# A fused transformer layer on 8 cores: V weights as f32 on ScalarE's queue, stores behind the loads of x, engine orders changed

## The chip, the cores and the metric

The kernel runs on the 8 cores of one Trainium2 chip. Each core has TensorE (PE), VectorE (DVE), ScalarE (ACT), GpSimd (POOL), SyncE (SP) and 16 DMA engines. Each core computes one of the eight sequences; the cores don't talk to one another. The metric is the device time of the slowest core, in microseconds (us).

## The reference

```python
xn = _layernorm(x, axis=-1)                  # x: (8, 2048, 1024) f32
Q, K, V = xn @ Wq.T + bq, xn @ Wk.T + bk, xn @ Wv.T + bv     # 16 heads of 64
scores = where(mask, Q K^T / 8, -1e9)        # 128 keys back, key 0 for all, row 0 sees all
attn = (softmax(scores) @ V) @ Wo.T + bo
shared = silu(xn @ Sg) * (xn @ Su) @ Sd      # 2048 wide
routed = sum over 2 experts of w_e * (silu(xn @ Wg[e]) * (xn @ Wu[e]) @ Wd[e])   # w: top 1 by a router
out = x + attn + routed + shared
```

The layer norm has no weights. The first stage of the kernel makes it, transposes its result, and multiplies it with half of Wv, with the router and with Wq and Wk of the first pair of heads.

## The kernel before

A core has 2048 rows of x: 16 tiles (`NT`) of 128 rows by 1024 columns. The program has stages in this order: the opening described here, attention over 8 pairs of heads with other products filled in between, the shared FFN, and the routed FFN over tokens gathered by expert. Each engine has its own program, a list in fixed order; semaphores tie them together.

In the opening, every tile goes through the same steps:

- SP loads it as f32 into one of four buffers `stx` (L1201; the first tile L1193). Before tile n it waits for the normalised tile n-4 and stores that as bf16 in DRAM (`keep_xn`, L1196), for the gather of the routed stage. A tile is 512 KB in, 256 KB out.
- VectorE makes its statistics (`stats`, L634, L635, L637). ScalarE makes 1/sqrt(var + eps) as a logarithm and an exponential (`rstd`, L921, L924). VectorE makes the shift (`shift`, L643). ScalarE applies both (`apply`, L932) and writes one of four bf16 buffers `xnb`.
- TensorE transposes the tile in eight pieces into one of two PSUM banks (`transposes`, L299); ScalarE copies it to `xnT` (`xnt_evac`, L937).
- TensorE multiplies it with the first half of Wv (`first_v`, L312, eight matmuls of 512 columns) into one of three banks, and with the router's weights (L318). VectorE adds bv and writes V (`first_v_evac`, L647).
- After every fourth tile TensorE makes a q group and a k group of 512 rows (`fill`, L338, 16 matmuls). VectorE takes them out of PSUM (L667, L683). For the first it also copies one column each (L678, L692).

TensorE's order is transposes(n+1), first_v(n), and the groups after n = 3, 7, 11, 15. Router constants (`router_weights`, L622 to L627) are made on VectorE between the statistics of tiles 1 and 2, from `cst`, which ScalarE's queue loads first (L957). POOL's queue loads the identity, both pieces of the first half of Wv (L1041, cast to bf16 by the DMA), and Wq and Wk of pair 0 (L1036). It then clears parts of V tile by tile, loads further weights at tiles 9, 11 and 13, and clears `E0` and `V0` when all stores have landed. L1163 is POOL's addition of bo to x, in a late stage. Attention starts with the first scores at L393.

Of the kernel before, what the change touches and what calls it, by code (L numbers as in the profile page):

```python
# [5 lines left out]
F32 = mybir.dt.float32  # L6
# [14 lines left out]
NPT = 4  # L21
NST = 16 * NP
# [78 lines left out]
def emit(nc, known):  # L101
# [58 lines left out]
    stx = [part(hTr, 4096 * i, [D], F32) for i in range(3)] + [part(e3, 0, [D], F32)]  # L160
    xnb = [part(hTr, 12288 + 2048 * i, [D]) for i in range(2)] + [part(e3, 4096 + 2048 * i, [D]) for i in range(2)]
# [64 lines left out]
    x_in = [signal(f"x_in{i}") for i in range(4)]  # L226
    wv_in = [signal(f"wv_in{i}") for i in range(3)]
# [5 lines left out]
    bv_in, bo_in = signal("bv_in"), signal("bo_in")  # L233
# [10 lines left out]
    set_pool, set_vec = signal("set_pool"), signal("set_vec")  # L244
    ln_vec, ln_act, ln_mm = signal("ln_vec"), signal("ln_act"), signal("ln_mm")
# [45 lines left out]
    def tensor_program(pe):  # L291
        def transposes(nt):
# [5 lines left out]
            for td in range(8):  # L298
                mm = pe.transpose(pbT[nt % 2][:, 128 * td:128 * (td + 1)], xnb[nt % 4][:, 128 * td:128 * (td + 1)],  # L299
                                  ident[:])  # L300
            mm.then_inc(ln_mm.sem, ln_mm.tick("xnT", nt))

        def first_v(nt):
            pe.wait_ge(ln_act.sem, ln_act.at("xnT", nt))
            if nt == 0:
                pe.wait_ge(wv_in[0].sem, 16)
            if nt >= 3:
                pe.wait_ge(v_vec.sem, v_vec.at(nt - 3))
            for td in range(8):
                if nt == 0 and td == 4:  # L310
                    pe.wait_ge(wv_in[2].sem, 16)
# [10 lines left out]
        def fill(key, i, last):  # L322
# [17 lines left out]
            elif key[0] == "v":  # L340
                nt = key[1]
                if nt == 0 and i == 0:
                    pe.wait_ge(wv_in[1].sem, 16)
# [272 lines left out]
    def vector_program(v):  # L616
# [12 lines left out]
        def stats(nt):  # L629
            st = stat[:, nt % 4, :]  # L630
            v.wait_ge(x_in[nt % 4].sem, 16 * (nt // 4 + 1))
            if nt >= 4:
                v.wait_ge(ln_act.sem, ln_act.at("xn", nt - 4))
            v.bn_stats(st[:, 0:6], stx[nt % 4][:, 0:512])  # L634
            v.bn_stats(st[:, 6:12], stx[nt % 4][:, 512:1024]).then_inc(ln_vec.sem, ln_vec.tick("bn", nt))  # L635
# [27 lines left out]
        def fill_evac(key):  # L663
# [121 lines left out]
        def normalize(c):  # L785
# [3 lines left out]
            v.wait_ge(den_act.sem, den_act.at("rec", c))  # L789
            v.tensor_mul(aTh[it // 4][0:64, it % 4, 256 * cc:256 * (cc + 1)], bank[0:64, 0:256], R[0:64, :])  # L790
# [512 lines left out]
```

## Time and profile before

| | us |
|---|---|
| median of 3 timed runs | 1118.94 |
| lowest and highest of them | 1085.85, 1236.37 |
| profiled execution | 1079.09 |
| its span, slowest core (7) | 1077.5 |
| spans of the 8 cores | 1071.6 to 1077.5 |
| mean granted TensorE clock of the cores | 0.990 to 0.994 |

The span goes from the first to the last instruction of the slowest core; the execution's own time has what lies around it as well. All rows in this document are of core 7. Instructions are named by engine and line; `out<-in` are the names of tiles without buffer numbers (`hT`, `e` and `a` are regions that hold several tiles in turn; `pb` is PSUM). What stands in brackets behind an instruction is the idle time of its engine ahead of it and what ended that.

### The profile page before, as it was taken

How to read it: one execution, taken by the hardware profiler on the slowest of the kernel's cores; microseconds unless marked ns; L12 is line 12 of the kernel's file. 1: busy time of each engine (PE TensorE's matmuls, PEld its weight loads, DVE VectorE, ACT ScalarE, POOL GpSimd, SP SyncE). 2: the span in 40 equal slices, each digit the busy share in tenths (PEclk: the TensorE clock that was granted, in tenths of full speed). 3: DMA queues.
4: the chain of work that ended last, by engine and by line, in shares of the span. 5: the costliest groups of instructions: out<-in, count | busy, mean ns of one | idle time of the engine just before them, and what ended most of it. 6: DMA issues, size and time to landing. Idle time of an engine off the chain costs nothing.

```text
span 1077.5 us, 19333 instructions; the slowest of 8 cores (1071.6 to 1077.5 us)
## 1 busy us (share of the span) xinstructions
PE 1036.2 (96%) x6883; PEld 601.9 (56%) x6883; DVE 437.2 (41%) x832; ACT 363.6 (34%) x686; POOL 276.6 (26%) x296
## 2 busy tenths in 40 slices
PE   3889999999999999999999999999999999999994
PEld 1444454555554444444444444688888888844442
DVE  2755766688742221122111111355554544533331
ACT  3755666688741111111011100022222222244251
POOL 1114335664310000010243332010001000067653
PEclk9899999999999999999999999999999999999997
DMA  9671112343019832210343464155465534078532
GB/s 224 208 187 23 20 21 11 14 57 62 1 50 166 137 58 40 40 20 1 108 134 117 141 151 133 59 108 89 90 119 102 89 68 79 4 179 191 185 108 89
DMA packets 34060, 99.22 MB, mean 92 GB/s; under 512 B 8112, under 2 KB 8112, under 8 KB 31280
## 3 DMA queue, kind: packets, MB, share of 16 engines
q0 software_dynamic: 17216, 67.47, 32.1%
q1 hardware_dynamic: 16464, 29.93, 8.6%
q8 instruction: 59, 0.97, 0.4%
q10 hardware_dynamic: 288, 0.58, 0.2%
q14 instruction: 33, 0.27, 0.1%
HBM read 124.99 MB, written 22.05 MB: 136 GB/s over the span
## 4 chain that ended last, share of the span: by engine, by line
PE 92%; DMA 3%; DVE 2%; issue 1%; ACT 1%; DVEq 0%; POOL 0%; SPq 0%; ACTq 0%; POOLq 0%
PE pb L595 12%; PE pb L558 12%; PE pb L568 12%; PE pb L489 10%; PE pb L525 10%; PE pb L338 10%; PE pb L500 9%; PE pb L522 5%; DMA hT<-x 3%; PE pb L344 3%; PE pb L393 2%; PE pb L312 1%; PE pb L414 1%; PE pb L350 1%; PE pb L426 1%
## 5 line engine op out<-in xcount | busy, mean ns | idle before, releaser
L558 PE MATMUL pb<-xr,e 128*128 128x256 bf16 x1008 | 133.6, 273 | 0.9 <-DVE e L868 0.9
L568 PE MATMUL pb<-xr,e 128*128 128x256 bf16 x1008 | 133.6, 273 | 0.0
L338 PE MATMUL pb<-xr,e 128*128 128x512 bf16 x512 | 130.2, 380 | 1.7 <-DVE e L667 1.7
L1016 ACT ACTIVATE hT<-pb 128x256 bf16<-128x256 f32 x126 | 48.4, 384 | 228.1 <-PE pb L558 228.1
L489 PE MATMUL pb<-xr,gur 128*128 128x512 bf16 x512 | 119.8, 379 | 0.5 <-DVE e L700 0.5
L525 PE MATMUL pb<-e,hT 128*128 128x512 bf16 x512 | 115.7, 379 | 0.0
L500 PE MATMUL pb<-xr,gur 128*128 128x512 bf16 x448 | 105.8, 379 | 0.0
L558 PEld LDWEIGHTS pb<-xr,e 128*128 128x128 bf16 x1008 | 98.5, 98 | 12.7 <-issue 1.1
L568 PEld LDWEIGHTS pb<-xr,e 128*128 128x128 bf16 x1008 | 98.6, 98 | 11.4
L1072 POOL TENSOR_TENSOR misc<-misc 128x512 bf16<-128x512 bf16 x64 | 74.2, 1159 | 117.2 <-ACT misc L986 117.1
L835 DVE TENSOR_TENSOR hT<-hT,pb 128x512 bf16<-128x512 bf16 x56 | 38.5, 687 | 151.3 <-PE pb L500 151.3
L875 DVE TENSOR_TENSOR hT<-hT,pb 128x256 bf16<-128x256 bf16 x126 | 53.0, 421 | 104.2 <-PE pb L568 104.2
L1007 ACT ACTIVATE hT<-pb 128x512 bf16<-128x512 f32 x64 | 38.1, 598 | 167.9 <-PE pb L489 167.9
L595 PE MATMUL pb<-xr,hT 128*128 128x512 bf16 x392 | 89.2, 379 | 0.0
L525 PEld LDWEIGHTS pb<-e,hT 128*128 128x128 bf16 x512 | 50.1, 98 | 60.4
L489 PEld LDWEIGHTS pb<-xr,gur 128*128 128x128 bf16 x512 | 49.9, 98 | 60.6 <-issue 0.9
L842 DVE TENSOR_TENSOR misc<-pb,misc 128x512 f32<-128x512 f32 x32 | 22.1, 692 | 151.8 <-PE pb L525 129.4
L868 DVE COPY e<-e 128x2048 bf16 x112 | 76.6, 686 | 2.9 <-issue 2.6
L986 ACT ACTIVATE misc<-pb 128x512 bf16<-128x512 f32 (+1 forms) x128 | 67.6, 580 | 21.1 <-PE pb L393 20.5
L500 PEld LDWEIGHTS pb<-xr,gur 128*128 128x128 bf16 x448 | 43.8, 98 | 52.9
L338 PEld LDWEIGHTS pb<-xr,e 128*128 128x128 bf16 x512 | 45.4, 98 | 49.8 <-issue 11.1
L1028 ACT COPY xr<-e 128x4096 bf16 x14 | 50.3, 3606 | 64.4 <-PE pb L595 52.8
(153 smaller groups left out, 1282.6 us busy)
## 6 DMA issues: line engine op xcount, KB each, us to landing
e<-GUr POOLq DMA_DIRECT2D x16, 1024.0 KB, 10.1
gur<-GUs POOLq DMA_DIRECT2D x16, 512.0 KB, 7.0
misc<-x SPq DMA_DIRECT2D x32, 256.0 KB, 3.1
z<-misc SPq DMA_DIRECT2D x32, 256.0 KB, 2.0
hT<-x SPq DMA_DIRECT2D x12, 512.0 KB, 7.1
e<-Wqk POOLq DMA_DIRECT2D x8, 512.0 KB, 7.4
e<-Ds POOLq DMA_DIRECT2D x2, 2048.0 KB, 21.4
e<-Dr POOLq DMA_DIRECT2D x8, 512.0 KB, 10.5
```

Source lines behind the costliest of these rows:

```text
L338: mm = pe.matmul(bank[:], wqk[it % 2][:, 0 if kind == "q" else 1, i, :], xnT[:, i, 512 * n:512 * (n + 1)], start=(i == 0), stop=(i == 7))
L489: mm = pe.matmul(pb[GB[k % 4]][:], gu[f % 4][:, 0, td, :], xnT[:, td, 512 * n:512 * (n + 1)], start=(td == 0), stop=(td == 7))
L500: mm = pe.matmul(pb[UB[k % 4]][:], gu[f % 4][:, 1, td, :], xnT[:, td, 512 * n:512 * (n + 1)], start=(td == 0), stop=(td == 7))
L522: pe.matmul(bank[:], aTh[it // 4][:, it % 4, 128 * nt:128 * (nt + 1)], wo[dh][:, it, :], start=(it == 0), stop=False)
L525: mm = pe.matmul(bank[:], hT[:, f, 128 * nt:128 * (nt + 1)], wd[dh][:, f, :], start=False, stop=(f == 15))
L558: mm = pe.matmul(pb[GB[n % 4]][:, 0:GSLOTS], wts[:, 0, td, :], xs(td, GSLOTS * g, GSLOTS * (g + 1)), start=(td == 0), stop=(td == 7))
L568: mm = pe.matmul(pb[UB[n % 4]][:, 0:GSLOTS], wts[:, 1, td, :], xs(td, GSLOTS * g, GSLOTS * (g + 1)), start=(td == 0), stop=(td == 7))
L595: mm = pe.matmul(bank[:], hr[f][:, 128 * t:128 * (t + 1)], w, start=(f == 0), stop=(f == 15))
L868: v.tensor_copy(sel[d % 4], raw[f % 2][:, bass.ds(pick[i + 1], 2048)]).then_inc(sel_vec.sem, sel_vec.tick(d))
L875: v.tensor_mul(hk, hk, pb[UB[n % 4]][:, 0:GSLOTS]).then_inc(ru_vec.sem, ru_vec.tick(n))
L986: s.activation(pt[i % NPT][:, 0:n], pb[i % 2][:, 0:n], AF.Exp, scale=0.125).then_inc(exp_act.sem, exp_act.tick(i))
L1072: g.tensor_mul(P[:, 0:n], P[:, 0:n], mask[:, 0 if i % 16 == 1 else 1, 0:n]).then_inc(msk_pool.sem, msk_pool.tick(i))
```

## The change

- ScalarE's queue loads the first half of Wv as f32 in four pieces of 512 KB, ahead of the constants. POOL converts each to bf16 and only then issues the load of Wq and Wk of pair 0. TensorE waits for the conversions piece by piece.
- `stx` has five buffers, `xnb` sixteen (in `a0`, `gur` and `hT`). SP issues all loads of x, and behind them the sixteen stores. Waits for the stores move: the first eight are waited for by the first `normalize` of attention, which writes `a0`; the others by POOL ahead of the first loads into `gur`. POOL clears `E0` as soon as tile 15 is normalised.
- VectorE's loop is now evacuation of V(n-1), shift(n+2), stats(n+3); it was stats, shift, evacuation. ScalarE's is now copy(n), apply(n+2), rstd(n+3); it was copy, rstd, apply.
- bv is loaded in two halves, the second at tile 12 on ScalarE's queue.

The diff, cut to its core (what is left out: declarations of semaphores, buffer indices, waits for the halves of bv):

```diff
@@ -157,8 +158,10 @@
     aTh = [part(a0, 0, [4, T]), part(a1, 0, [4, T])]
     wv = [part(a1, 8192 * ih, [8, 512]) for ih in range(2)]
     hT = part(hTr, 0, [16, T])
-    stx = [part(hTr, 4096 * i, [D], F32) for i in range(3)] + [part(e3, 0, [D], F32)]
-    xnb = [part(hTr, 12288 + 2048 * i, [D]) for i in range(2)] + [part(e3, 4096 + 2048 * i, [D]) for i in range(2)]
+    stx = [part(hTr, 4096 * i, [D], F32) for i in range(3)] + [part(e3, 4096 * i, [D], F32) for i in range(2)]
+    xnb = [part(a0, 2048 * i, [D]) for i in range(8)] + [part(gur, 4096 + 2048 * i, [D]) for i in range(6)] + [
+        part(hTr, 12288 + 2048 * i, [D]) for i in range(2)]
+    wvf = [part(a1, 8192 + 4096 * i, [1024], F32) for i in range(2)] + [part(e1, 4096 * i, [1024], F32) for i in range(2)]
     V = part(hTr, 16384, [NT, VR])
     vones = part(hTr, 16384, [NT * VR // 2], F32).rearrange("p (k a b) -> p k a b", k=NT, a=3 * NP)
     Qp = [part(e0, 0, [T]), part(e1, 0, [T])]
...
@@ -296,19 +300,17 @@
             if nt >= 2:
                 pe.wait_ge(ln_act.sem, ln_act.at("xnT", nt - 2))
             for td in range(8):
-                mm = pe.transpose(pbT[nt % 2][:, 128 * td:128 * (td + 1)], xnb[nt % 4][:, 128 * td:128 * (td + 1)],
+                mm = pe.transpose(pbT[nt % 2][:, 128 * td:128 * (td + 1)], xnb[nt][:, 128 * td:128 * (td + 1)],
                                   ident[:])
             mm.then_inc(ln_mm.sem, ln_mm.tick("xnT", nt))
 
         def first_v(nt):
             pe.wait_ge(ln_act.sem, ln_act.at("xnT", nt))
-            if nt == 0:
-                pe.wait_ge(wv_in[0].sem, 16)
             if nt >= 3:
                 pe.wait_ge(v_vec.sem, v_vec.at(nt - 3))
             for td in range(8):
-                if nt == 0 and td == 4:
-                    pe.wait_ge(wv_in[2].sem, 16)
+                if nt == 0 and td % 2 == 0:
+                    pe.wait_ge(wv_pool.sem, wv_pool.at(td // 2))
                 mm = pe.matmul(pb[nt % 3][:], xnT[:, td, 128 * nt:128 * (nt + 1)], wv[0][:, td, :],
                                start=(td == 0), stop=(td == 7))
             mm.then_inc(v_mm.sem, v_mm.tick(nt))
...
@@ -628,11 +630,11 @@
 
         def stats(nt):
             st = stat[:, nt % 4, :]
-            v.wait_ge(x_in[nt % 4].sem, 16 * (nt // 4 + 1))
+            v.wait_ge(x_in[nt % NX].sem, 16 * (nt // NX + 1))
             if nt >= 4:
                 v.wait_ge(ln_act.sem, ln_act.at("xn", nt - 4))
-            v.bn_stats(st[:, 0:6], stx[nt % 4][:, 0:512])
-            v.bn_stats(st[:, 6:12], stx[nt % 4][:, 512:1024]).then_inc(ln_vec.sem, ln_vec.tick("bn", nt))
+            v.bn_stats(st[:, 0:6], stx[nt % NX][:, 0:512])
+            v.bn_stats(st[:, 6:12], stx[nt % NX][:, 512:1024]).then_inc(ln_vec.sem, ln_vec.tick("bn", nt))
             v.wait_ge(ln_vec.sem, ln_vec.at("bn", nt))
             v.bn_aggr(st[:, 12:14], st[:, 0:12]).then_inc(ln_vec.sem, ln_vec.tick("var", nt))
...
@@ -718,12 +722,12 @@
         router_weights()
         stats(2)
         for nt in range(NT):
+            if nt >= 1:
+                first_v_evac(nt - 1)
+            if nt + 2 < NT:
+                shift(nt + 2)
             if nt + 3 < NT:
                 stats(nt + 3)
-            if nt + 2 < NT:
-                shift(nt + 2)
-            if nt >= 1:
-                first_v_evac(nt - 1)
         first_v_evac(NT - 1)
         v.tensor_copy(padi, cst[:, 41:77]).then_inc(set_vec.sem, set_vec.tick("padi"))
...
@@ -787,6 +791,9 @@
             bank = chunk_bank(c)
             R = rec[c % 2]
             v.wait_ge(den_act.sem, den_act.at("rec", c))
+            if c == 0:
+                v.wait_ge(xn_out[0].sem, 64)
+                v.wait_ge(xn_out[1].sem, 64)
             v.tensor_mul(aTh[it // 4][0:64, it % 4, 256 * cc:256 * (cc + 1)], bank[0:64, 0:256], R[0:64, :])
             v.tensor_mul(aTh[it // 4][64:128, it % 4, 256 * cc:256 * (cc + 1)], bank[64:128, 256:512], R[64:128, :]).then_inc(
                 nrm_vec.sem, nrm_vec.tick(c))
...
@@ -926,10 +933,7 @@
         def apply(nt):
             st = stat[:, nt % 4, :]
             s.wait_ge(ln_vec.sem, ln_vec.at("shift", nt))
-            if nt >= 4:
-                s.wait_ge(ln_mm.sem, ln_mm.at("xnT", nt - 4))
-                s.wait_ge(xn_out[nt % 4].sem, 16 * (nt // 4))
-            s.activation(xnb[nt % 4], stx[nt % 4], AF.Identity, bias=st[:, 15:16], scale=st[:, 14:15]).then_inc(
+            s.activation(xnb[nt], stx[nt % NX], AF.Identity, bias=st[:, 15:16], scale=st[:, 14:15]).then_inc(
                 ln_act.sem, ln_act.tick("xn", nt))
 
         def xnt_evac(nt):
...
@@ -954,21 +958,25 @@
                 s.activation(P0[:, :, 2 * it:2 * it + 2], fill_bank(key)[:, 0:32].rearrange("p (a b) -> p a b", a=16),
                              AF.Exp, scale=0.125).then_inc(fill_act.sem, fill_act.tick(*key))
 
+        for i in range(4):
+            s.dma_start(out=wvf[i], in_=dWv[0, :, 1024 * i:1024 * i + 1024]).then_inc(wvf_in[i].sem, 16)
         s.dma_start(out=cst[:], in_=dcst).then_inc(cst_in.sem, 16)
         s.wait_ge(set_vec.sem, set_vec.at("kons"))
         s.activation(lnd[0][:, 0:1], kons[:, 0:1], AF.Ln)
         rstd(0)
         apply(0)
-        s.dma_start(out=bvb, in_=dbv.broadcast_to([128, D])).then_inc(bv_in.sem, 16)
+        s.dma_start(out=bvb[:, 0:512], in_=dbv[:, 0:512].broadcast_to([128, 512])).then_inc(bv_in[0].sem, 16)
         rstd(1)
         apply(1)
         rstd(2)
         for nt in range(NT):
             xnt_evac(nt)
+            if nt + 2 < NT:
+                apply(nt + 2)
             if nt + 3 < NT:
                 rstd(nt + 3)
-            if nt + 2 < NT:
-                apply(nt + 2)
+            if nt == 12:
+                s.dma_start(out=bvb[:, 512:1024], in_=dbv[:, 512:1024].broadcast_to([128, 512])).then_inc(bv_in[1].sem, 16)
 
         def den_rec(c):
             bank = chunk_bank(c)
...
@@ -1037,9 +1045,10 @@
                 wqk_in[it % 2].sem, 16)
 
         g.dma_start(out=ident[:], in_=dident).then_inc(ident_in.sem, 16)
-        for half in range(2):
-            g.dma_start(out=wv[0].rearrange("p t d -> p (t d)")[:, 2048 * half:2048 * half + 2048],
-                        in_=dWv[0, :, 2048 * half:2048 * half + 2048]).then_inc(wv_in[2 * half].sem, 16)
+        for i in range(4):
+            g.wait_ge(wvf_in[i].sem, 16)
+            g.tensor_copy(wv[0][:, 2 * i:2 * i + 2, :], wvf[i].rearrange("p (t d) -> p t d", t=2)).then_inc(
+                wv_pool.sem, wv_pool.tick(i))
         load_wqk(0)
         for nt in range(NT):
             g.wait_ge(ln_act.sem, ln_act.at("xn", nt))
...
@@ -1055,11 +1064,10 @@
             if nt == 11:
                 g.dma_start(out=mask.rearrange("p a b -> p (a b)"), in_=dmask).then_inc(mask_in.sem, 16)
             if nt == 13:
-                g.dma_start(out=wv[1].rearrange("p t d -> p (t d)"), in_=dWv[1]).then_inc(wv_in[1].sem, 16)
+                g.wait_ge(wv_pool.sem, wv_pool.at(3))
+                g.dma_start(out=wv[1].rearrange("p t d -> p (t d)"), in_=dWv[1]).then_inc(wv_in.sem, 16)
         v_set.then_inc(set_pool.sem, set_pool.tick("V"))
-        g.wait_ge(ln_mm.sem, ln_mm.at("xnT", NT - 1))
-        for i in range(4):
-            g.wait_ge(xn_out[i].sem, 64)
+        g.wait_ge(ln_act.sem, ln_act.at("xn", NT - 1))
         for i in range(2):
             g.memset(E0[i], 0.0).then_inc(set_pool.sem, set_pool.tick("E0", i))
         g.dma_start(out=tri, in_=dtri).then_inc(tri_in.sem, 16)
...
@@ -1133,6 +1141,8 @@
             if i % 16 == 4 and i >= 16 * 5 and i < 16 * 7:
                 if i // 16 == 5:
                     g.wait_ge(fill_vec.sem, fill_vec.at("v", NT - 1))
+                    g.wait_ge(xn_out[2].sem, 64)
+                    g.wait_ge(xn_out[3].sem, 64)
                 load_gu(2 * (i // 16 - 5))
                 load_gu(2 * (i // 16 - 5) + 1)
             if on_pool(i):
...
@@ -1190,17 +1200,16 @@
 
 
     def sync_program(sy):
-        sy.dma_start(out=stx[0], in_=dx[0:128, :]).then_inc(x_in[0].sem, 16)
-        def keep_xn(nt):
+        def load_tile(nt):
+            if nt >= NX:
+                sy.wait_ge(ln_act.sem, ln_act.at("xn", nt - NX))
+            sy.dma_start(out=stx[nt % NX], in_=dx[128 * nt:128 * (nt + 1), :]).then_inc(x_in[nt % NX].sem, 16)
+
+        for nt in range(NT):
+            load_tile(nt)
+        for nt in range(NT):
             sy.wait_ge(ln_act.sem, ln_act.at("xn", nt))
-            sy.dma_start(out=dxn[128 * nt:128 * (nt + 1), :], in_=xnb[nt % 4]).then_inc(xn_out[nt % 4].sem, 16)
-
-        for nt in range(1, NT):
-            if nt >= 4:
-                keep_xn(nt - 4)
-            sy.dma_start(out=stx[nt % 4], in_=dx[128 * nt:128 * (nt + 1), :]).then_inc(x_in[nt % 4].sem, 16)
-        for nt in range(NT - 4, NT):
-            keep_xn(nt)
+            sy.dma_start(out=dxn[128 * nt:128 * (nt + 1), :], in_=xnb[nt]).then_inc(xn_out[nt // 4].sem, 16)
         sy.wait_ge(set_vec.sem, set_vec.at("padi"))
         sy.dma_start(out=dslot.rearrange("(p s) c -> p (s c)", p=128), in_=padi).then_inc(pad_out.sem, 16)
         sy.wait_ge(set_pool.sem, set_pool.at("V0"))
```

VectorE, from the evacuation of V of tile 3 and of the first q and k groups on; `stat` are the statistics, `Q0z` and `K0z` the single columns. Before:

```order
L647 TENSOR_TENSOR hT<-pb,gur 128x4x2x64
L667 TENSOR_SCALAR e<-pb,cst_s 128x512
L678 COPY Q0z<-e 64x1 x2
L683 TENSOR_SCALAR e<-pb,cst_s 128x512
L692 COPY K0z<-e 64x1 x2
L634 BN_STATS stat<-hT 128x6
L635 BN_STATS stat<-hT 128x6
L637 BN_AGGR stat<-stat 128x2
L643 SCALAR_TENSOR_TENSOR stat<-stat 128x1
L647 TENSOR_TENSOR hT<-pb,gur 128x4x2x64
```

With the change:

```order
L649 TENSOR_TENSOR hT<-pb,gur 128x4x2x64
L669 TENSOR_SCALAR e<-pb,cst_s 128x512
L680 COPY Q0z<-e 64x1 x2
L685 TENSOR_SCALAR e<-pb,cst_s 128x512
L694 COPY K0z<-e 64x1 x2
L645 SCALAR_TENSOR_TENSOR stat<-stat 128x1
L636 BN_STATS stat<-hT 128x6
L637 BN_STATS stat<-hT 128x6
L639 BN_AGGR stat<-stat 128x2
L649 TENSOR_TENSOR hT<-pb,gur 128x4x2x64
```

The statistics (L634 to L637, now L636 to L639) stood ahead of the next tile's evacuation L647; now the shift comes ahead of the statistics, and both behind the evacuations.

ScalarE from its start to the copy (L937, now L941) of the second tile. Before:

```order
L957 DMA cst_s<-cst 128x114
L959 ACTIVATE misc<-kons 128x1
...
L921 ACTIVATE stat<-stat,kons 128x1
L924 ACTIVATE stat<-stat 128x1
L937 COPY xr<-pb 128x8x128
L921 ACTIVATE stat<-stat,kons 128x1
L924 ACTIVATE stat<-stat 128x1
L932 ACTIVATE e<-hT,stat 128x1024
L937 COPY xr<-pb 128x8x128
```

With the change:

```order
L962 DMA a<-Wv 128x1024 x2
L962 DMA e<-Wv 128x1024 x2
L963 DMA cst_s<-cst 128x114
L965 ACTIVATE misc<-kons 128x1
...
L928 ACTIVATE stat<-stat,kons 128x1
L931 ACTIVATE stat<-stat 128x1
L941 COPY xr<-pb 128x8x128
L936 ACTIVATE a<-hT,stat 128x1024
L928 ACTIVATE stat<-stat,kons 128x1
L931 ACTIVATE stat<-stat 128x1
L941 COPY xr<-pb 128x8x128
```

Four loads of Wv stand ahead of the constants, and in the loop the apply (L932, now L936) has moved from behind the logarithm and exponential (L921, L924, now L928, L931) to ahead of them.

## Rows read from the trace of the kernel before

**Rows 1.** The page, busy time of the engines.

```profile
PE 1036.2 (96%) x6883; PEld 601.9 (56%) x6883; DVE 437.2 (41%) x832; ACT 363.6 (34%) x686; POOL 276.6 (26%) x296
```

**Rows 2.** Chain of waits, 0 to 120 us: start, us, what.

```profile
11.15 15.23 DMA hT<-x
...
81.98 3.48 PE pb L338 x16
```

**Rows 3.** Stretches: PE, PEld, DVE, ACT, POOL busy us, TensorE clock, DMA share, GB/s.

```profile
3.00:6.00 3.00, 0.00 (x0) 0.00 (x0) 0.00 (x0) 0.06 (x1) 0.97 (x2) 1.00 0.83 234
18.00:21.00 3.00, 0.55 (x3) 0.09 (x2) 1.62 (x4) 0.25 (x1) 0.00 (x0) 1.00 1.08 203
24.00:27.00 3.00, 2.51 (x16) 1.09 (x14) 0.46 (x1) 0.00 (x0) 0.00 (x0) 1.00 1.04 382
30.00:33.00 3.00, 2.79 (x13) 1.57 (x14) 2.64 (x8) 2.91 (x5) 0.62 (x2) 0.50 0.73 202
45.00:48.00 3.00, 2.29 (x24) 1.37 (x23) 2.90 (x7) 2.91 (x5) 0.31 (x1) 1.00 0.37 104
```

**Rows 4.** Order in time, opening: start, us, engine, line, operation.

```profile
11.79 0.16 DVE L622 TENSOR_TENSOR thr<-cst_s 128x1 f32<-128x1 f32 x1
...
13.19 0.69 DVE L634 BATCH_NORM_STATS2 stat<-hT 128x6 f32<-128x512 f32 x1 [0.61 <-DMA hT<-x]
...
14.88 0.29 ACT L921 ACTIVATE stat<-stat,kons 128x1 f32<-128x1 f32 x1 [1.70 <-DVE stat L637]
...
15.38 0.99 ACT L937 COPY xr<-pb 128x1024 bf16<-128x1024 bf16 x1
...
16.62 0.59 PE L312 MATMUL pb<-a,xr 128*128 128x512 bf16 x1 [2.29 <-ACT xr L937]
```

**Rows 5.** Order in time, 31 to 43 us.

```profile
31.02 3.62 PE L312 MATMUL pb<-a,xr 128*128 128x512 bf16 x8
...
34.69 0.96 PE L299 MATMUL pb<-ident_s,hT 128*128 128x128 bf16 x8
...
35.48 1.89 PE L312 MATMUL pb<-a,xr 128*128 128x512 bf16 x8
...
37.41 3.61 PE L338 MATMUL pb<-xr,e 128*128 128x512 bf16 x16
...
41.14 0.75 DVE L683 TENSOR_SCALAR e<-pb,cst_s 128x512 bf16<-128x512 f32 x1 [0.49 <-PE pb L338]
...
42.41 0.69 DVE L634 BATCH_NORM_STATS2 stat<-hT 128x6 f32<-128x512 f32 x1
```

**Rows 6.** Order in time, 46 to 50 us.

```profile
46.23 0.16 DVE L643 SCALAR_TENSOR_TENSOR stat<-stat 128x1 f32<-128x1 f32 x1
46.33 0.69 DVE L647 TENSOR_TENSOR hT<-pb,gur 128x512 bf16<-128x512 f32 x1
...
46.94 0.69 DVE L634 BATCH_NORM_STATS2 stat<-hT 128x6 f32<-128x512 f32 x1
...
47.07 1.89 PE L312 MATMUL pb<-a,xr 128*128 128x512 bf16 x8 [0.29 <-DVE hT L647]
...
47.30 1.24 ACT L932 ACTIVATE hT<-hT,stat 128x1024 bf16<-128x1024 f32 x1
...
49.06 0.69 DVE L647 TENSOR_TENSOR hT<-pb,gur 128x512 bf16<-128x512 f32 x1 [0.41 <-PE pb L312]
```

**Rows 7.** Lines L957 (constants), L1196 (stores), L1201 (loads of x), one by one.

```profile
L957 ACTq DMA_DIRECT2D cst_s<-cst x1: 414/414/414, 1.1 to 1.1; - x1
...
DMA to landing us min/median/max: 5.8/5.8/5.8
...
DMA to landing us min/median/max: 2.3/4.2/13.6
...
DMA to landing us min/median/max: 4.1/7.1/16.5
```

**Rows 8.** Groups of instructions on POOL: count, busy us, mean ns, idle before.

```profile
L1163 POOL TENSOR_TENSOR misc<-misc 128x512 f32<-128x512 f32 x32 | 40.6, 1270 | 56.8 <-DMA misc<-x 56.3
```

More of the change, by code:

```diff
@@ L21 @@
 NPT = 4
+NX = 5
 NST = 16 * NP
@@ L225, in emit @@
     ident_in, mask_in = signal("ident_in"), signal("mask_in")
-    x_in = [signal(f"x_in{i}") for i in range(4)]
-    wv_in = [signal(f"wv_in{i}") for i in range(3)]
+    x_in = [signal(f"x_in{i}") for i in range(NX)]
+    wvf_in, wv_in = [signal(f"wvf_in{i}") for i in range(4)], signal("wv_in")
     wqk_in = [signal(f"wqk_in{i}") for i in range(2)]
@@ L232, in emit @@
     wd_in = [signal(f"wd_in{i}") for i in range(2)]
-    bv_in, bo_in = signal("bv_in"), signal("bo_in")
+    bv_in, bo_in = [signal("bv_in0"), signal("bv_in1")], signal("bo_in")
     xr_in = [signal("xr_in0"), signal("xr_in1")]
@@ L244, in emit @@
     set_pool, set_vec = signal("set_pool"), signal("set_vec")
+    wv_pool = signal("wv_pool")
     ln_vec, ln_act, ln_mm = signal("ln_vec"), signal("ln_act"), signal("ln_mm")
@@ L342, in fill @@
                 if nt == 0 and i == 0:
-                    pe.wait_ge(wv_in[1].sem, 16)
+                    pe.wait_ge(wv_in.sem, 16)
                 mm = pe.matmul(bank[:], xnT[:, i, 128 * nt:128 * (nt + 1)], wv[1][:, i, :],
@@ L695, in fill_evac @@
                 v.wait_ge(fill_mm.sem, fill_mm.at(*key))
+                if key[1] == 0:
+                    v.wait_ge(bv_in[1].sem, 16)
                 v_evac(key[1], 1, fill_bank(key)).then_inc(fill_vec.sem, fill_vec.tick(*key))
@@ L707, in first_v_evac @@
             if nt == 0:
-                v.wait_ge(bv_in.sem, 16)
+                v.wait_ge(bv_in[0].sem, 16)
             v_evac(nt, 0, pb[nt % 3]).then_inc(v_vec.sem, v_vec.tick(nt))
```

## The prediction

> **What bounds the kernel now.** I read four views in this order. First the page's busy times: TensorE works 96% of the span [rows 1], so the only idle time that can be won back is some 40 us, and the question is where it lies. The chain of waits answers that: it runs through TensorE alone from 81.98 us on, and in front of that through loads of tiles of x, the longest from 11.15 us for 15.23 [rows 2]. The change touches this opening stage and hardly anything behind it. Its last TensorE work is the pair of q and k groups that starts at 81.98 and takes 3.48, so the stage ends at 85.46 us; I forecast that end and move the rest of the span with it. Third, the table of stretches shows why x is late: with three queues loading, the DMA engines are full (share 1.08, 203 GB/s between 18 and 21 us); with x alone they move 382 GB/s [rows 3]. After the stop for x the TensorE clock is granted at 0.50, 1.2 GHz, in the stretch from 30 us [rows 3]. Fourth, the order in time gives the distances between dependent instructions [rows 4 to 6], which I use below as a ruler.
>
> **The change part by part.**
>
> *Loads and stores.* Sixteen stores of 256 KB leave the front of the stage and go behind the loads of x. The loads no longer wait for them, have five buffers, and tile n+5 waits only for the normalising of tile n. The whole of x then runs ahead. A load takes 4.1 us at best, 7.1 in the median [rows 7], and five tiles in the new loop take over 15 us, so I cost waits for x behind the fifth tile at nothing; without that cover each late tile would cost its full delay. The stores land later, but normalising of attention and the loads into `gur` that wait for them come after 90 us, and their 4.2 MB are 11 us at 382 GB/s. Wqk for pair 0 is issued after the fourth conversion on POOL, near 17 us, and is first needed at 32: hidden. The second half of bv costs ScalarE one issue, hidden too. On SP the initial table of slots and the rows of V0 stand behind all sixteen stores; they wait for work at the end of the stage anyway.
>
> *The constants.* They were the first DMA of ScalarE's queue and landed after 5.8 us [rows 7]. Now 2 MB of V weights go ahead of them on that queue, and SP's five tiles compete. How a queue with work ahead behaves is shown by the stores now: one of 256 KB behind a load of x took up to 13.6 us to land, 4.2 in the median [rows 7]. The Trainium skill, DMA: Bandwidth & Descriptors, section Queues, rings and completion order, says that on each DMA engine descriptors of one queue are consumed in order, while the engine goes round between queues by packets; by that rule the constants come last. If they could pass the weights, they would land at about 7 us as before, and V(0) would come up to 3 us earlier, when its weights are there. The trace agrees with the order (13.6 us). So ahead of or with the constants go four tiles of x and four pieces of weights, 8 x 0.524 MB, and 0.09 MB of small ones: 4.28 MB. Between 3 and 6 us the start gives 234 GB/s, 0.70 MB; I take the other 3.58 MB at 382 GB/s, 9.4 us: landing at 15.4 us. Bounds: 6.9 us, where they land now (1.1 + 5.8), and, at 234 GB/s throughout, 21.3 us.
>
> *Why that matters.* VectorE executes the router's constants before the statistics of tile 2. From the first of these operations to free it is 13.19 - 0.61 - 11.79 = 0.79; from the statistics to ScalarE's logarithm 1.69; to the copy of the transposed tile 0.50; to TensorE's first V matmul 1.24 [rows 4]. V(0) starts at 15.4 + 4.22 = 19.6 us. Before, it started at 16.6 and stopped for its second half of weights; x for tile 4 was then the later wait (11.15 + 15.23 = 26.4 [rows 2]), and this is what the change takes away.
>
> *Conversion on POOL.* Not in the trace. The nearest row is POOL's f32 addition, which reads 1024 values per partition in 1.27 us [rows 8], as much as a copy of 1024; I take that. The bounds are nothing and 2.54, two such additions. The fourth piece lands with tile 3 near 15.3 and is ready by 17.9 at the latest, against a use after 19.6: hidden.
>
> *The engine orders.* This part works against the other. Until now VectorE made the statistics and the shift ahead, and only then took V out of PSUM; ScalarE's next apply waited for nothing from TensorE. Now V's evacuation stands first, then shift, then statistics. From V(n) to its evacuation 1.99 (47.07 to 49.06), to the shift 0.61 (46.33 to 46.94), shift to statistics 0.10, statistics to logarithm 1.69, logarithm to the copy 0.50, copy to V(n+2) 1.24 [rows 4, 6]. The loop is 6.13 us for two tiles; TensorE alone needs 1.93 for V and about 0.40 for the transposes (half the 0.79 they took at the low clock), 2.33 a tile [rows 5]. Worse is the stretch after each q and k group. VectorE is held for the group's second evacuation (3.73 after the group's start, then 1.27 until free [rows 5]), and only then come shift, statistics, logarithm and ScalarE's copy: 0.10 + 1.69 + 0.50 + 1.24 = 3.53. V(n+2) starts 8.53 us behind the group's start. (1.27 has two small copies in it which only the first group makes; for the others it is a little high.)
>
> **The sum.** V(0) runs at the low clock, 3.67 to the transposes and 0.79 for those [rows 5]: V(1) at 24.1. One loop: V(3) at 30.2, first group at 32.1. Each of the next two rounds, a group and four tiles, is 8.53 + 6.13 + 1.93 = 16.6: 48.7 and 65.3. In the last four no statistics are left, so after 8.53 TensorE sets the pace: + 2.33 + 1.93 + 1.93 = 14.7, last group at 80.0, end 83.5 against 85.46. That is 1.9 us less. The first group comes 5.3 us earlier than now (37.41), and the loops give 3.4 of them back. The profiled execution lasted 1079.09 us (span 1077.5); the sum gives **1077.2**. The three timed runs were 1085.85 to 1236.37 with median 1118.94; my sum is made against the profiled one, at the low end, and says nothing about what lifted the others.
>
> A rule of the skill speaks against half of the change: the same page, section Issuing engines are not separate DMA queues, says that starting DMAs from several engines only saves the time of starting them. First the rows: one queue alone keeps the DMA engines at 1.04, three queues at 1.08 [rows 3]. The trace agrees, and I gave the new queue no rate of its own. If it had one, the 2.19 MB of ScalarE's queue would be in at 6 + 1.49 / 0.382 = 9.9 us, the constants 5.5 us earlier than in the sum.
>
> **The rivals.**
>
> *The loads decide, the order does not.* For it: the chain names x three times. Against it: the distances above leave ScalarE no slack. Then a tile costs what ScalarE works on it, 0.99 for the copy, 1.24 for the apply and 0.50 for logarithm and exponential [rows 4, 6], 2.73, and four tiles and a group 14.4: 32.1 + 3 x 14.4 + 3.5 = 78.8, so 6.7 us less, **1072.4**. At best TensorE sets the pace, 4 x 2.33 + 3.48 = 12.8 a round: 74.0, **1067.6**.
>
> *The constants come late.* Slower than before: every us past 15.4 is a us at V(0), and from 17.3 on the change costs time. At 21.3 the end is 89.4, **1083.0**. For it: the queues at 1.08 move less than one alone. Against: those 203 GB/s count half-width results of a converting load.
>
> *The clock falls again.* In the new loop TensorE idles over a fifth of the time. It fell to 0.50 after the stop before 30 us. A V at the low clock costs 3.67 - 1.93 = 1.74 more, a group its 3.48 again; a spell that catches one group and two V costs 7.0: end 90.5, **1084**. If it stayed low throughout, three rounds and the last group would cost 24.5, **1102**. Against: between 45 and 48 us TensorE was busy for 2.29 of 3.00, and the clock was granted in full [rows 3].
>
> *It does not do what it says.* If loads of weights crowd out x (or POOL is slow with them), the opening is as late as now and only the slower loops remain: first group at 37.4, end 88.8, **1082.4**.
>
> **How the numbers follow.** Chances: forecast 0.48, loads decide 0.21, late constants 0.11, clock 0.12, no effect 0.08. Predicted time 1077.2. The low end is the best case of the first rival, 1067. At the top stand 1082 to 1084, and the timed runs may lie 7 us over the profiled one as the lowest of them did (1085.85 against 1079.09): 1093. Two per cent, about what a measurement of this kernel tells from no change, is 21.6 us; the best case gives half of that; at the other end only the clock low throughout passes it. I leave 0.03 for faster and 0.06 for slower, more there because several of the costs could come together.
>
> **What would show it.** In the new profile: the constants' landing at 15 to 16 us and VectorE's first router operation right behind it; V(0) at 19 to 20; no wait of VectorE for x after tile 4; the first q group at 32, the distances of the groups' starts 16.6, 16.6 and 14.7, against a mean of 14.9 now ((81.98 - 37.41) / 3); ScalarE's apply waiting for the shift and its logarithm for the statistics; the first scores at 84. The prediction is wrong if x still holds VectorE after 30 us, if the first two distances are 14, or if anything behind 90 us waits for the stores.

## The result

The kernel with the change takes 1086.65 us (median), the kernel before 1079.64, timed beside it: a ratio of 1.0062, 95% interval 1.0047 to 1.0076. The change makes it slower by 0.6%, some 7 us. Runs in which one half of the chip was disturbed (three of the 20 after, four of the 20 before, up to 1255.58 us) are left out of all medians and ratios here; with them the two medians are 1086.79 and 1079.77, and they are in the 1118.94 shown ahead of the prediction and in the 1081.75 that the expectation of e12 quotes.

The forecast was 1077.2, some 2 us faster. The time lies in my range and within 2%, but on the other side of no change.

**The chain of waits** (start, us, what), core 7, 0 to 100 us, answers to [rows 2]:

```profile
3.94 19.15 DMA cst_s<-cst
...
27.33 3.43 PE pb L314 x8
...
39.64 3.49 PE pb L340 x16
...
56.16 3.49 PE pb L340 x16
...
72.06 3.49 PE pb L340 x16
...
86.53 3.48 PE pb L340 x16
```

The loads of x are gone from the chain. In their place stands one DMA, the constants, issued at 3.94 us and landed at 23.1. On this core the groups start 16.5, 15.9 and 14.5 us apart, and the last ends at 90.0 where it ended at 85.46.

**The stretches** of core 7 (columns as in [rows 3]):

```profile
3.00:6.00 3.00, 0.00 (x0) 0.00 (x0) 0.00 (x0) 1.17 (x1) 0.00 (x0) 1.00 0.97 227
6.00:9.00 3.00, 0.00 (x0) 0.00 (x0) 0.07 (x1) 0.31 (x2) 0.00 (x0) 1.00 0.87 240
...
12.00:15.00 3.00, 1.01 (x8) 0.77 (x8) 1.60 (x4) 1.37 (x3) 1.04 (x1) 1.00 1.00 345
15.00:18.00 3.00, 1.01 (x8) 0.78 (x8) 0.06 (x1) 1.24 (x1) 1.04 (x1) 1.00 1.00 262
18.00:21.00 3.00, 0.00 (x0) 0.00 (x0) 0.00 (x0) 0.00 (x0) 0.30 (x1) 1.00 0.99 262
```

The DMA engines are nearly full (next to last number, 0.87 to 1.00 in these rows) but move 227 to 345 GB/s; between 18 and 21 us no engine but POOL has any work.

**In order of time**, core 7 (columns as in [rows 4]); the constants' wait, then the first group and what follows it:

```profile
20.70 1.04 POOL L1050 CAST a<-e 128x1024 bf16<-128x1024 f32 x1 [3.65 <-DMA e<-Wv]
...
23.18 0.16 DVE L624 TENSOR_TENSOR thr<-cst_s 128x1 f32<-128x1 f32 x1 [8.12 <-DMA cst_s<-cst]
...
25.59 0.29 ACT L928 ACTIVATE stat<-stat,kons 128x1 f32<-128x1 f32 x1 [9.20 <-DVE stat L639]
...
27.33 1.01 PE L314 MATMUL pb<-a,xr 128*128 128x512 bf16 x2 [9.78 <-ACT xr L941]
```

```profile
39.50 3.61 PE L340 MATMUL pb<-xr,e 128*128 128x512 bf16 x16
...
43.23 0.75 DVE L685 TENSOR_SCALAR e<-pb,cst_s 128x512 bf16<-128x512 f32 x1 [0.49 <-PE pb L340]
...
44.49 0.16 DVE L645 SCALAR_TENSOR_TENSOR stat<-stat 128x1 f32<-128x1 f32 x1
44.57 0.69 DVE L636 BATCH_NORM_STATS2 stat<-hT 128x6 f32<-128x512 f32 x1
44.75 1.24 ACT L936 ACTIVATE a<-hT,stat 128x1024 bf16<-128x1024 f32 x1 [3.99 <-DVE stat L645]
...
46.26 0.29 ACT L928 ACTIVATE stat<-stat,kons 128x1 f32<-128x1 f32 x1 [0.27 <-DVE stat L639]
...
46.75 0.99 ACT L941 COPY xr<-pb 128x1024 bf16<-128x1024 bf16 x1
...
47.99 1.89 PE L314 MATMUL pb<-a,xr 128*128 128x512 bf16 x8 [1.14 <-ACT xr L941]
```

VectorE idles 8.12 us for the constants with the statistics of tile 2 queued behind; TensorE's V(0) waits 9.78. In the second part V(5) starts at 47.99, 8.49 us after the group, by the path that the prediction follows: second evacuation, shift, statistics, logarithm, copy. ScalarE stands for 3.99 us for a shift that could have been made before the group.

**Core by core.** Over the eight cores of the profiled execution, the constants' first use is at 20.5 to 23.3 us (before 10.2 to 12.5), V(0) at 24.8 to 28.3 (14.9 to 17.7), the first scores at 89.6 to 91.5, mean 90.4 (78.6 to 85.4, mean 82.1). The opening became 8.3 us longer in the mean, the mean span 8.1. On core 7, the only one shown of before, the opening grew by 4.5: it was the latest of the eight.

The distances differ as well. The first is 16.5 or 16.6 us on cores 1, 3, 4 and 7, and 17.6 to 18.1 on cores 0, 2, 5 and 6; the third is 16.1 on cores 0 and 5 and 14.5 on the others. On the cores with the longer distances the granted clock fell behind the group. Core 5, its V(5) and two stretches:

```profile
46.38 3.46 PE L314 MATMUL pb<-a,xr 128*128 128x512 bf16 x8 [1.17 <-ACT xr L941]
```

```profile
45.00:48.00 3.00, 1.83 (x8) 0.62 (x6) 1.76 (x5) 2.91 (x6) 0.31 (x1) 0.70 0.60 175
48.00:51.00 3.00, 3.00 (x25) 1.55 (x24) 1.05 (x3) 0.86 (x2) 0.00 (x0) 0.73 0.59 175
```

This V took 3.46 us, where the same eight matmuls took 1.89 on core 7 (47.99 above), whose clock is 1.00 in all stretches of its opening.

### The profile page after: what moved, and what is told of

Its sections match the earlier page's. It is cut to its first block, busy times and chain, and to the rows that moved or that the text cites. A ratio compares the mean times of both kernels' runs of the same rounds, so it can differ in the third digit from the quotient of the medians.

```text
span 1084.6 us, 19335 instructions; the slowest of 8 cores (1081.9 to 1084.6 us)
## 1 busy us (share of the span) xinstructions
PE 1031.9 (95%) x6883; PEld 599.8 (55%) x6883; DVE 437.4 (40%) x832; ACT 363.1 (33%) x686; POOL 282.1 (26%) x298
## 4 chain that ended last, share of the span: by engine, by line
PE 89%; DMA 3%; DVE 3%; issue 2%; ACT 1%; DVEq 0%; POOL 0%; another core or an unknown queue 0%; ACTq 0%; POOLq 0%
PE pb L560 11%; PE pb L570 11%; PE pb L491 10%; PE pb L527 10%; PE pb L340 10%; PE pb L597 9%; PE pb L502 9%; PE pb L524 5%; PE pb L346 3%; DMA cst_s<-cst 2%; PE pb L395 2%; PE pb L314 2%; PE pb L416 1%; PE pb L352 1%; PE pb L428 1%
## 5 line engine op out<-in xcount | busy, mean ns | idle before, releaser
L560 PEld LDWEIGHTS pb<-xr,e 128*128 128x128 bf16 x1008 | 98.5, 98 | 12.7 <-issue 1.1
L570 PEld LDWEIGHTS pb<-xr,e 128*128 128x128 bf16 x1008 | 98.7, 98 | 11.4
L597 PE MATMUL pb<-xr,hT 128*128 128x512 bf16 x392 | 89.2, 379 | 0.0
## 6 DMA issues: line engine op xcount, KB each, us to landing
e<-GUr POOLq DMA_DIRECT2D x16, 1024.0 KB, 10.2
e<-Dr POOLq DMA_DIRECT2D x8, 512.0 KB, 12.4
```

The source lines that it names most:

```text
L560: mm = pe.matmul(pb[GB[n % 4]][:, 0:GSLOTS], wts[:, 0, td, :], xs(td, GSLOTS * g, GSLOTS * (g + 1)), start=(td == 0), stop=(td == 7))
L570: mm = pe.matmul(pb[UB[n % 4]][:, 0:GSLOTS], wts[:, 1, td, :], xs(td, GSLOTS * g, GSLOTS * (g + 1)), start=(td == 0), stop=(td == 7))
L597: mm = pe.matmul(bank[:], hr[f][:, 128 * t:128 * (t + 1)], w, start=(f == 0), stop=(f == 15))
```

## The experiments

Every version was profiled; each was timed beside the kernel before except e10, which ran once. "us" is the median of the n runs that count, the ratio is to the kernel before in the same comparison, whose median lay between 1079.6 and 1080.8, so that times of different comparisons are uncertain by about 1 us against each other. "V(0)" and "end" (the first scores) are means of the eight cores in the profile, "rest" is the mean span less that end.

| version | us | n | ratio, 95% interval | V(0) | end | rest |
|---|---|---|---|---|---|---|
| before | 1079.64 | 16 | | 16.1 | 82.1 | 992.8 |
| after | 1086.65 | 17 | 1.0047 to 1.0076 | 26.5 | 90.4 | 992.7 |
| e1 constants first | 1083.21 | 9 | 0.9997 to 1.0059 | 17.5 | 86.3 | 992.3 |
| e2 old orders | 1078.13 | 10 | 0.9966 to 1.0029 | 27.3 | 81.7 | 992.6 |
| e3 both | 1073.30 | 4 | 0.9906 to 0.9953 | 17.4 | 77.0 | 993.1 |
| e4 before, new orders | 1082.81 | 7 | 0.9989 to 1.0059 | 16.8 | 86.0 | 992.4 |
| e5 e3, ScalarE new | 1073.11 | 7 | 0.9932 to 0.9968 | 17.3 | 77.3 | 992.6 |
| e6 e3, VectorE new | 1090.31 | 3 | 1.0081 to 1.0121 | 17.4 | 95.2 | 992.3 |
| e7 e3, stores between | 1073.80 | 4 | 0.9922 to 0.9955 | 17.4 | 77.9 | 992.2 |
| e8 e3, Wv cast by DMA | 1074.80 | 4 | 0.9930 to 0.9964 | 16.9 | 77.3 | 993.9 |
| e9 e3, four buffers | 1078.18 | 7 | 0.9941 to 1.0025 | 17.4 | 76.7 | 999.5 |
| e10 after, tile 2 held back | 1084.75 | 1 | | 23.3 | 88.1 | 992.3 |
| e11 e3, tile 5 held back | 1075.04 | 4 | 0.9926 to 0.9961 | 17.3 | 77.6 | 992.9 |
| e12 e9 and e7 | 1077.86 | 10 | 0.9939 to 0.9996 | 17.4 | 79.3 | 993.9 |

The last column is what allows the opening to be read alone: the rest is the same within 1.7 us in all but e9. Each profile is of one execution, and in e3 (1076.89), e8, e11 and e12 (1086.15) it is the slowest of those counted, in e9 (1083.99) the second slowest.

**e1, e2, e3: the two suspects, apart and together.** My theory after the result: two terms act, the constants behind the weights and the engines' orders.

```diff
+        s.dma_start(out=cst[:], in_=dcst).then_inc(cst_in.sem, 16)
         for i in range(4):
             s.dma_start(out=wvf[i], in_=dWv[0, :, 1024 * i:1024 * i + 1024]).then_inc(wvf_in[i].sem, 16)
-        s.dma_start(out=cst[:], in_=dcst).then_inc(cst_in.sem, 16)
```

> Theory 'constants': the changed kernel lost its lead because the constants stand behind 2 MB of V weights on ScalarE's queue (landing 19.15 us after issue). With them first, V(0) is held only by tile 2 and the fourth conversion, near 19 to 22 us instead of 27.3; the opening of core 7 ends near 83 instead of 90.0, and the time is 1080, 7 less than the changed kernel (1086.8) and level with the one before (1079.8). Theory 'loads crowd' (rival: the f32 weights keep x and themselves late, the constants only came in together with them): V(0) moves by 2 us at most, time 1084 to 1087. The distances between the q and k groups stay 16 to 17 us in both.

e2 is the change with the loops of VectorE and ScalarE as they were, e3 has both edits:

```diff
-            if nt >= 1:
-                first_v_evac(nt - 1)
-            if nt + 2 < NT:
-                shift(nt + 2)
             if nt + 3 < NT:
                 stats(nt + 3)
+            if nt + 2 < NT:
+                shift(nt + 2)
+            if nt >= 1:
+                first_v_evac(nt - 1)
...
             xnt_evac(nt)
-            if nt + 2 < NT:
-                apply(nt + 2)
             if nt + 3 < NT:
                 rstd(nt + 3)
+            if nt + 2 < NT:
+                apply(nt + 2)
```

> All of the change but the orders: VectorE's and ScalarE's loops are those of before, the constants stay behind the weights. Theory 'orders cost' (the new loops give back what the loads gain): distances of the first two groups 14.2 and 13.7 instead of 16.7 and 15.9, opening ends near 82, time 1078.5. Rival 'orders are neutral' (the distances are set by something else, ScalarE's own work or the loads): distances stay near 16.5, time 1086 to 1087.

> Constants first and the old orders, everything else as changed. If both theories hold and their gains add: opening ends near 74 to 75, time near 1071, 8 to 9 less than before, 15 less than the changed kernel. If only the constants count: 1080. If only the orders count: 1078.5. If they don't add, because with V(0) early the loads of x become the bound: 1075 to 1078, with VectorE waiting for tiles 4 to 8.

Against the kernel with the change, e1 is 3.4 us faster, e2 8.5, e3 13.4 (ends of the opening: 4.1, 8.7 and 13.4 earlier): two costs that nearly add up, the orders the larger. e1 and e2 alone are not clear of the kernel before, whose ratio of 1 lies in their intervals; e3 is faster than both kernels, by less than if all had added up (1071 was expected): VectorE waits 1.4 to 3.8 us for x on its cores behind 20 us. In e2 the groups start 14.0, 13.4 and 12.5 apart on all eight cores, in after 16.5, 15.9 and 14.5 at best. e1 missed both of its theories' times: V(0) came earlier than expected and the end later.

In e1 the constants land 4.1 to 6.4 us after their issue and V(0) comes 9.0 us earlier, but the end only 4.1. What takes the other half shows in e3, core 1, in order of time:

```profile
17.97 2.72 PE L314 MATMUL pb<-a,xr 128*128 128x512 bf16 x6 [1.85 <-ACT xr L941]
...
22.95 1.04 POOL L1050 CAST a<-e 128x1024 bf16<-128x1024 f32 x1 [3.60 <-DMA e<-Wv]
...
24.14 1.01 PE L314 MATMUL pb<-a,xr 128*128 128x512 bf16 x2 [3.44 <-POOL a L1050]
```

V(0) begins at 17.97, takes three quarters of its weights and stops 3.44 us for the last, which lands at 22.9. On the eight cores of e3 this last conversion starts at 21.1 to 22.9 us. So the whole queue of ScalarE is late, not the constants alone. Even with the constants first the change as made ends its opening at 86.3, 4.2 us after the kernel before.

**e4: the orders alone.** The kernel before, with both loops in the order of the change: the diff of e2 read backwards, and nothing else.

> The kernel before with only the new orders of VectorE's and ScalarE's loops. Theory 'orders cost': distances of the groups near 16.8, 16.3 and 14.3 in place of 14.2, 17.6 and 12.7 (the wait for x in the second hides a part), opening longer by 3 to 5 us, time 1083 to 1085. Rival 'orders are neutral or help' (evacuating V first frees the PSUM bank earlier, for which TensorE is seen waiting 0.3 us): 1078 to 1080.

It has the distances 16.5 (17.8 to 18.0 on three cores, where the clock fell), 15.9 and 14.1, and its opening ends 3.9 us later in the mean than that of the kernel before (86.0 against 82.1). The orders lengthen the opening without any of the new loads; the time of the whole is 2 us above the kernel before in its own comparison (1080.78), but its interval reaches from 0.9989 to 1.0059.

**e5, e6: which of the two orders.** Each is e3 with one loop of the change.

> As e3_both (constants first, old orders), but ScalarE's loop keeps its new order: copy, apply, rstd. Theory 'VectorE's order is the cost' : the statistics still stand ahead of the evacuation, so ScalarE's logarithm finds them ready and its own order doesn't matter: group distances 14.0 to 14.4, time 1073 to 1074, as e3_both. Rival 'ScalarE's order is the cost' (apply ahead of the logarithm holds up the copy for TensorE): distances 16 and more, time 1080 to 1083.

> As e3_both, but VectorE's loop keeps its new order (evacuation, shift, statistics) while ScalarE's is the old one (copy, rstd, apply). Theory 'VectorE's order is the cost': the logarithm of tile n+3 now has to wait for statistics that stand behind an evacuation, and the apply of n+2 comes behind it, so the loop is longer than with both new: group distances 18 to 19, 18.6 and 15.4, opening ends near 90, time 1087 to 1090, slower than e1_const_first (1083.3). Rival 'ScalarE's order is the cost': as e3_both, 1073.

With VectorE's old order, ScalarE's is neutral (1073.11, distances 14.1, 13.5, 12.5); VectorE's is the cost. Alone it costs 17.0 us over e3, and with ScalarE's new order beside it (e1) 9.9, so next to a late VectorE ScalarE's new order saves 7.1. The distances of e6 are 19.8 to 20.9, 18.2 to 19.5 and 15.2 to 16.8, longer than expected. It costs more alone, since ScalarE's old order puts the logarithm, which waits for the late statistics, ahead of an apply that is ready. e6, core 2, in order of time behind the first group, and two of its stretches:

```profile
43.28 0.29 ACT L928 ACTIVATE stat<-stat,kons 128x1 f32<-128x1 f32 x1 [5.33 <-DVE stat L639]
...
43.77 1.23 ACT L936 ACTIVATE a<-hT,stat 128x1024 bf16<-128x1024 f32 x1
...
45.25 1.01 PE L303 MATMUL pb<-ident_s,a 128*128 128x128 bf16 x8 [2.77 <-ACT a L936]
```

```profile
42.00:45.00 3.00, 0.48 (x10) 0.28 (x8) 2.68 (x7) 1.63 (x4) 0.00 (x0) 1.00 0.00 0
45.00:48.00 3.00, 2.75 (x13) 1.52 (x14) 0.64 (x2) 2.91 (x5) 0.62 (x2) 0.51 0.56 165
```

TensorE, idle for most of 42 to 45 us, then runs at a granted clock of 0.51 (1.2 GHz). This is my clock rival, on every core of a version that stops TensorE longer than the change does. In after the waits behind the first group are 0.78 and 1.14 us on core 7, where the clock stays at 1.00, and 0.78 and 1.17 on core 5, where it falls to 0.70. With VectorE's old order (e2, e3, e5) it falls on no core between the first group and the end of the opening. So the falls are a part of what the orders cost. No run separates them; the excess of the longer distances over 16.5 and 14.5 makes 1.1 us in the mean of the eight cores (8.8 / 8), an estimate.

**e10: what sets the constants' landing.** The kernel with the change, in which SP holds the third tile of x back until the constants are in:

```diff
         for nt in range(NT):
+            if nt == 2:
+                sy.wait_ge(cst_in.sem, 16)
             load_tile(nt)
```

> The changed kernel, but SP asks for tile 2 only when the constants have landed; so two tiles of x and the four pieces of weights go ahead of them, 3.15 MB and 0.09 of small ones, where nine pieces and parts of tiles 5 and 6 did. If the constants' landing is set by the bytes ahead of them on all queues at about 280 GB/s: they land at 14 to 15 us in place of 20.5 to 23.3. If it is set by their own queue alone (2.19 MB in both cases): landing stays at 20 or later. The time is not the point: tile 2 itself now comes late, near 20 us; 1082 to 1086 as one look.

The landing fell from 17.2 to 19.2 us after the issue to 11.0 to 12.4, on all eight cores, and the first use from 20.5 to 23.3 to 14.4 to 16.5. The landings lie at 14.3 to 16.4 us, where 14 to 15 was expected. So the constants wait for the bytes of the other queue too, and not only for those ahead of them in their own. The rate hardly changed: 272 and 290 GB/s in these stretches of core 1, against 262 and 310 on the same core in after.

```profile
6.00:9.00 3.00, 0.00 (x0) 0.00 (x0) 0.02 (x1) 0.22 (x2) 0.00 (x0) 1.00 0.89 272
9.00:12.00 3.00, 0.00 (x0) 0.00 (x0) 1.64 (x4) 0.81 (x3) 1.03 (x1) 1.00 1.03 290
```

**e7, e8, e11: are the loads worth anything.** All are e3 with one edit. e7 puts the stores back between the loads (tile n's store ahead of the load of tile n+5), e8 has Wv on POOL's queue, cast by the DMA in two halves as in the kernel before, and e11 adds to SP's loop:

```diff
+            if nt == 5:
+                sy.wait_ge(wvf_in[3].sem, 16)
```

> As e3_both, but every store of a normalised tile stands ahead of the load that reuses its buffer, as in the kernel before (five buffers for x and sixteen for the result stay). If the stores took DMA time from the loads: the first group comes 2 to 4 us later and VectorE waits for tiles 5 to 8, time 1075 to 1078. If the loads run ahead anyway: same as e3_both within 1 us, 1073.

> As e3_both, but the first half of Wv comes as in the kernel before: two loads on POOL's queue, cast by the DMA, Wqk of pair 0 right behind them, no conversion on POOL. If the f32 route helps (Wqk's load out of the crowd, pieces of a quarter, even sharing with x): tile 4 comes near 25 instead of 21 us, the first group 2 to 3 us later, time 1075 to 1077. If the route is worth nothing, as the same bytes go through the same engines: 1073. If it hurts, since TensorE waits for the fourth conversion until 24 us: 1071 to 1072.

> As e3_both, but SP asks for tile 5 only when the fourth piece of weights has landed, so that tiles 5 and 6 don't share the DMA engines with it. The first V matmuls wait for the fourth conversion until 24 us in e3_both. If the bytes ahead set that landing: fourth conversion ends 1 to 2 us earlier, time 1072. If tile 5 is then late for VectorE: no gain or a loss of 1 to 2 us, 1073 to 1075.

None is told apart from e3 (1073.3): the medians lie 0.5 to 1.7 us above it, and all four intervals overlap. So the place of the stores and the f32 route are worth little here, 0.5 and 1.5 us by the medians of four runs. Holding tile 5 back brings the last conversion forward (start at 19.9 to 21.7 us, 21.1 to 22.9 in e3) and wins nothing: on two cores the first distance grows to 15.7.

**e9, e12: the fifth buffer.** `NX = 4`; e12 in addition has the stores between the loads.

> As e3_both, but four buffers for x instead of five: tile n+4 is loaded once tile n is normalised. Where does e3_both's gain of 7 us over the kernel before come from, now that neither the place of the stores nor the route of the weights gives it? Theory 'fifth buffer': with four, later tiles come late again as in the kernel before, first group 1 to 3 us later and a wait in the middle, time 1076 to 1080. Rival 'free result buffers' (sixteen of them: the normalising no longer waits for a store to land and for the transposes four tiles back): time stays 1073 to 1074.

e9 took 1078.18, within what 'fifth buffer' allowed. But its first group is not later than in e3, and in the profiled execution, one of the two slowest (1083.99), the opening ends as early as that of e3. The loss of that execution is behind the opening. TensorE's wait there, core 6 of e9 in order of time:

```profile
84.94 0.28 PE L419 MATMUL pb<-misc,hT 128*128 128x128 bf16 x2
90.32 0.58 PE L428 MATMUL pb<-e 128*128 128x256 bf16 x2 [5.10 <-DMA e<-hT]
```

This DMA brings the rows of `V0`, and SP issues it behind all sixteen stores. All eight cores of e9 wait for it, 0.9 to 5.7 us; in e3 three do, core 1 for 4.26; in e2 one does (1.06); in before and after none. That led to the last run:

> The faster version (constants first, old orders) with four buffers of x instead of five, as in the run that took 1081.75 us, but with the stores between the loads. In the trace of that run the opening ended on every core as early as with five buffers (75.6 to 78.6 us), and behind it TensorE waited 0.9 to 5.7 us at L428 for the rows of V0, which SP sends behind the sixteen stores. Theory 'V0's rows behind the stores are late once the opening is fast': with the stores between the loads that wait is gone on all cores, and the median is 1073 to 1076, as in the two versions with five buffers (1073.3 and 1073.8). Rival 'the fourth buffer is what costs': the wait goes but the median stays at 1078 to 1083. Second rival 'it is the last stage': the wait goes or stays, and the spread between the cores stems from waits at L597; the median then lies anywhere above 1076 with openings that end by 79.

With the stores between the loads the wait is gone on every core. The time is 1077.86, near the rival's 1078 to 1083 and above the theory's 1073 to 1076, and no different from that of e9; the opening ends at 76.3 to 82.2 (79.3 in the mean). VectorE waits for x again; its waits from 20 to 80 us on core 4 of e12 (us in total, times, longest), where e7 has 4.1 and 3.4 in the same rows:

```profile
DVE stat L636 <- DMA hT<-x: 8.3, 3, 3.8
...
DVE stat L636 <- DMA e<-x: 6.2, 3, 2.9
```

So four buffers cost more than five either way, 4.9 us with the stores behind (1078.18 against 1073.30) and 4.1 with them between (1077.86 against 1073.80). In the profiled executions this shows as late rows of V0 in the one and as late x in the other. This is not all of it: two cores of e9 and two of e12 have waits of 1.8 to 7.7 us at L597 in the last stage, which no core of e3 has. Their cause stays open, and with it why the median of e9 is what it is. No run takes the sixteen result buffers back.

## Why the prediction was wrong

**The step that failed is the landing of the constants.** The prediction has 15.4 us, within bounds of 6.9 and 21.3; on core 7 it was 23.1, past the upper one (their first use came at 20.5 to 23.3 on the eight cores). Two parts of that term were mis-sized. *The bytes:* I let only four tiles of x share the engines with the weights. From 3 to 23.1 us 5.64 MB moved, not 4.28: SP had issued five tiles by 4.7 us, and two more from 13.0 on. *The rate:* I took 382 GB/s, from a stretch in which I read x as loading alone [rows 3]; from 6 us on it was 4.96 MB in 17.1 us, 290 GB/s. The second gives 3.58 / 0.290 = 12.3 us instead of 9.4, the extra 1.36 MB give 4.7 more: 15.4 + 3.0 + 4.7 = 23.1. The rate differs by core, 283 to 317 GB/s from 6 to 21 us; it lies between the 382 and the 203 GB/s that I set aside [rows 3]. e10 shows the first part on the chip.

V(0) followed at 27.3 instead of 19.6. Behind it the sum held on core 7: 12.2 us to the first group for 12.5, and 46.9 over the three distances for 47.9. So the end at 89.9 for 83.5, 6.4 us, is 7.7 at V(0) less 1.3.

**The same miss hid a second one.** I had the fourth piece of the weights land near 15.3. Its conversion starts at 20.70 in after and at 22.95 on core 1 of e3. By the prediction's break-even, constants before 17.3 us would make the change a gain. In e1 they are first used at 11.4 to 13.7 us, and it is still not faster than the kernel before.

**The orders were sized right where the clock held, but the comparison with before was not.** Forecast distances 16.6, 16.6, 14.7; measured 16.5, 15.9, 14.5 on core 7. Group to V(n+2) 8.53 against 8.49. But I let them give only 3.4 us back, against a mean of 14.9. That mean was core 7's: its distances before were 14.2, 17.5 and 12.7, and in the 17.5 VectorE waits 4.8 us for x, which the same change removes. With loads that keep up, the old orders need 14.0, 13.4 and 12.5 (e2, e3), and the new ones cost 8.5 us (1086.65 against 1078.13). The prediction's test, that distances of 14 would prove it wrong, came out for it.

**One core was read for eight.** Core 7 ends its opening before the change 3.3 us after the mean of the cores. A gain that is counted from the latest core is partly that core's lateness. On it the opening grew by 4.5 us where the mean grew by 8.3, and the rest of its 7.1 us of span came from elsewhere: in the last stage of after TensorE waits 2.2 us on this core for a load of `gur<-Dr` (0.4 on core 0, none on the others).

**The rivals.** "The constants come late" is what happened; it gave 1083.0 at 21.3 us, and was given 0.11. "The loads decide, the order does not" fell with e2. "The clock falls again" came true in part: behind the first group on cores 0, 2, 5 and 6 and behind the third on 0 and 5, catching a V each time, 1.1 to 1.6 us in the distance, where I had priced 7.0 for a group and two V; in e6 it fell on every core. "It does not do what it says" is half true: x does run ahead (VectorE waits for it only at tiles 0 and 1, 7.61 and 0.97 us on core 7), but the weights came no earlier: on this core their last part is there at 20.95 before the change and at 21.7 with it.

**What held.** The constants come in behind the four pieces: their first use at 23.18 follows the last conversion at 20.70, and issued first they are in after 4.1 to 6.4 us (e1). The Trainium skill, DMA: Bandwidth & Descriptors, section Queues, rings and completion order, says that each DMA engine consumes the descriptors of one queue in ring order; the trace agrees. The DMA share stands at 0.99 with 262 GB/s, and in e10 less on SP's queue brings the constants in sooner. The same page of the Trainium skill, section Issuing engines are not separate DMA queues, has DMAs of all issuing engines run on the same 16 DMA engines and interleave; the trace agrees. The conversion on POOL takes 1.03 to 1.04 us (I took 1.27) and is hidden in after. No engine waits for the stores behind 90 us in after; that this cover is thin I did not see, and e3 and e9 show it.

## What to carry to other kernels

Price a small DMA at the end of a loaded queue by everything that the other queues may put into the engines until it lands, at the rate of a stretch in which all of them load, and issue what the first consumer needs ahead of the bulk. When a change removes one wait and lengthens another path, compare the new path with the old one free of that wait, not with the distances of the old trace. Where all cores run the same program, read a stage's end on all of them before counting a gain.

## What the hardware showed beyond that

- With x on one queue and f32 weights on another, the DMA engines of core 7, nearly full, moved 227 to 345 GB/s in the stretches from 3 to 24 us (213 to 387 on the eight cores to 21 us), against 382 in the later stretch that I read as x alone [rows 3].
- A conversion of 128x1024 from f32 to bf16 on POOL takes 1.04 us, less than the f32 addition of 128x512 [rows 8].
- The granted clock does not follow from a wait alone: behind the first group of after it stayed at 1.00 on core 7 with waits of 0.78 and 1.14 us and fell to 0.70 on core 5 with 0.78 and 1.17. It fell to 0.51 in e6 behind a stretch with 0.48 of 3.00 us busy. What decides in the first case stays open. V(0) of after, behind 9.78 us of waiting, took 3.43 us at a granted clock that its row gives as 1.00, as long as the V at the lower clock; the rows do not explain it.
